# Local attention: rounded parts for the Wo product, norm rows on VectorE, a shorter key buffer, and new orders of work

### Which function is being tuned?

```python
def layer(x, wqkv, qs, ks, wo, lg, lb, w1, b1, w2, b2):
    q, k, v = split(shift_token(x) @ wqkv)      # 8 heads of 64
    q, k = l2norm(q) * qs, l2norm(k) * ks
    q, k = rotary_xpos(q, k)
    o = local_attention(q, k, v)                # windows of 64, looks at its own and the one before
    x = x + o @ wo                              # (n, 512) @ (512, 128)
    h = layernorm(shift_token(x)) * lg + lb
    a, g = split(h @ w1 + b1)                   # 341 each
    return x + (a * gelu(g)) @ w2 + b2

x = x + 0.5 * F(layernorm(x))                   # F: layer 0, then layer 1
x = x + causal_attention(layernorm(x))
x = x + 0.5 * F(layernorm(x))
```

### Which lines change?

The Wo weights and the attention output O are each held as a rounded high part and a rounded rest, and the Wo product becomes three rounded products for each of its four head pairs. ACT writes the high part of O from PSUM and DVE writes the rest from PSUM and the high part; before, DVE copied O once. `OT` had two slots and the parts have one. `KT` holds two chunks instead of a whole batch (512 columns and the 64 of the window before). ACT and POOL prepare `WOH` and `WOL` once at the start, out of a staging area inside `P`. `ln_rows` moves from POOL to DVE, with the factor first copied into two PSUM columns. `ROTA`, the order of every engine in `local`, and the unrolled ends are new; the lag of the MLP's first stages falls from 5 to 4 and that of the centring from 4 to 3.

```diff
 ROTA = [
-    [("K0", 0), ("P3", 2), ("O1", 2), ("S2", 1)],
-    [("V0", 0), ("S1", 1), ("V1", 0)],
-    [("K1", 0), ("CE", 4)],
-    [("Q0", 0), ("NR", 0), ("W2", 5), ("RS", 4)],
-    [("LT", 0), ("Q1", 0), ("S0", 1), ("VA", 4)],
-    [("TQ1", 1), ("P1", 2), ("G1", 5), ("S3", 1)],
-    [("TK0", 1), ("TK1", 1), ("G2", 5), ("WO", 2)],
-    [("TQ0", 1), ("P0", 2), ("P2", 2), ("O0", 2), ("YT", 5)],
+    [("RS", 4), ("TQ0", 1), ("TQ1", 1), ("S2", 1)],
+    [("K1", 0), ("NR", 0), ("CE", 3)],
+    [("YT", 5), ("P2", 2), ("S3", 1)],
+    [("P0", 2), ("Q1", 0), ("G2", 4), ("WO", 2)],
+    [("W2", 5), ("Q0", 0), ("G1", 4)],
+    [("LT", 0), ("P1", 2), ("P3", 2), ("O0", 2), ("V0", 0)],
+    [("TK0", 1), ("TK1", 1), ("S0", 1), ("O1", 2), ("VA", 3)],
+    [("K0", 0), ("S1", 1), ("V1", 0)],
 ]
...
-    KT = sb("KT", [NPAIR, WIN + SEQ])
+    KT = sb("KT", [NPAIR, WIN + 2 * CH])
-    OT = sb("OT", [2, NPAIR, CH])
+    OTH = sb("OTH", [NPAIR, CH], F32R)
+    OTL = sb("OTL", [NPAIR, CH], F32R)
-    WO = sb("WO", [DEPTH, NPAIR, 128])
+    WOH = sb("WOH", [DEPTH, NPAIR, 128], F32R)
+    WOL = sb("WOL", [DEPTH, NPAIR, 128], F32R)
...
         def wo(t):
...
             for p in range(NPAIR):
-                ins = pe.matmul(PS[:, b, 0:CH], WO[:, wl, p, :], OT[:, s, p, :], start=(p == 0), stop=(p == NPAIR - 1))
+                pe.matmul(PS[:, b, 0:CH], WOH[:, wl, p, :], OTH[:, p, :], start=(p == 0), stop=False)
+                pe.matmul(PS[:, b, 0:CH], WOL[:, wl, p, :], OTH[:, p, :], start=False, stop=False)
+                ins = pe.matmul(PS[:, b, 0:CH], WOH[:, wl, p, :], OTL[:, p, :], start=False, stop=(p == NPAIR - 1))
...
+        def ln_scale(t):
...
+            on.wait_ge(ln_rstd, outer(t))
+            vacant(on, "LT", t)
+            dve.tensor_copy(PS[:, bank["LT"], CH:CH + TPC], MV[:, m:m + 2, 1]).then_inc(ln_scaled, 1)
+
+        def ln_rows(t):
...
+            for i in range(TPC):
+                factor = PS[:, bank["LT"], CH + i:CH + i + 1].broadcast_to([128, 128])
+                ins = dve.scalar_tensor_tensor(XN[:, i, :], X[:, n + i, :], MV[:, m + i, 0:1], factor, ALU.subtract,
+                                               ALU.mult)
+            ins.then_inc(ln_out, 1)
...
-        def copy_o(t, i):
-            on.wait_ge(wo_mm, t - 1)
...
-            dve.tensor_copy(OT[:, t % 2, :, 128 * i:128 * i + 128],
-                            PS[:, bank[f"O{i}"], :].rearrange("p (n k) -> p n k", n=NPAIR)).then_inc(o_copied, 1)
+        def rest_of_o(t, i):
+            on.wait_ge(o_hi, TPC * t + i + 1)
+            dve.tensor_tensor(OTL[:, :, 128 * i:128 * i + 128],
+                              PS[:, bank[f"O{i}"], :].rearrange("p (n k) -> p n k", n=NPAIR),
+                              OTH[:, :, 128 * i:128 * i + 128].bitcast(F32), ALU.subtract).then_inc(o_copied, 1)
...
         def copy_k(t, i):
...
-            act.copy(KT[:, :, m:m + 128], PS[:, bank[f"TK{i}"], :].rearrange("p (n t) -> p n t", n=NPAIR)).then_inc(
-                k_copied, 1)
+            if i == 1 and t % CPB == 1:
+                act.copy(KT[:, :, 0:WIN], keys[:, :, 128 - WIN:128])
+            act.copy(KT[:, :, m:m + 128], keys).then_inc(k_copied, 1)
...
+        def split_o(t, i):
+            on.wait_ge(wo_mm, t)
+            on.wait_ge(valued, TPC * t + i + 1)
+            act.copy(OTH[:, :, 128 * i:128 * i + 128],
+                     PS[:, bank[f"O{i}"], :].rearrange("p (n k) -> p n k", n=NPAIR)).then_inc(o_hi, 1)
...
-        def ln_rows(t):
...
-            for i in range(TPC):
-                ins = pool.tensor_scalar(XN[:, i, :], X[:, n + i, :], MV[:, m + i, 0:1], MV[:, m + i, 1:2],
-                                        ALU.subtract, ALU.mult)
-            ins.then_inc(ln_out, 1)
```

The order of POOL in `local` stands here for the rest of the new orders:

```diff
         def local(start, end):
             for s in range(start + FIRST, end + LAGS - LAST):
-                row_rstd(s - 5)
-                ln_root(s)
-                ln_rows(s)
-                scale_p(s - 2, 0)
+                rotate_add(s - 1, 0, K)
+                rotate_add(s - 1, 0, Q)
+                rest_of_yc(s - 4)
+                rotate_add(s - 1, 1, K)
+                rest_of_hn(s - 5)
+                scale_p(s - 2, 0)
+                rotate_add(s - 1, 1, Q)
+                normalise_qk(s - 1, 0, K)
+                ln_root(s)
+                normalise_qk(s - 1, 1, K)
+                row_rstd(s - 4)
+                scale_p(s - 2, 1)
                 rest_of_y(s, 0)
                 rest_of_y(s, 1)
-                scale_p(s - 2, 1)
+                normalise_qk(s - 1, 0, Q)
+                normalise_qk(s - 1, 1, Q)
                 scale_p(s - 2, 2)
                 scale_p(s - 2, 3)
-                rotate_add(s, 0, K)
-                rest_of_hn(s - 5)
-                rest_of_yc(s - 4)
-                rotate_add(s, 0, Q)
-                rotate_add(s, 1, Q)
-                rotate_add(s, 1, K)
-                normalise_qk(s, 0, Q)
-                normalise_qk(s, 1, Q)
-                normalise_qk(s, 0, K)
-                normalise_qk(s, 1, K)
```

More of the change, by code:

```diff
@@ L254, in build_program @@
                       [rows_of[4], rows_of[7]]]
-    PF = [big[:, k * SEQ:(k + 1) * SEQ] for big in (bigq, bigo) for k in range(2)]
+    PF = [big[:, k * SEQ:(k + 1) * SEQ] for big in (bigq, bigp) for k in range(2)]
     WA = T1[:, 0, 0:3 * 128].rearrange("p (k m) -> p k m", k=3)
@@ L518, in scores @@
                         at = slice(64 * x, 64 * x + 64)
-                        k, m = within(t, i) + WIN * w, 128 * i + WIN * w
+                        k, m = t % 2 * CH + 128 * i + WIN * w, 128 * i + WIN * w
                         ins = pe.matmul(PS[64 * w:64 * w + 64, bank[f"S{2 * i + x}"], 128 * p:128 * p + 128],
@@ L551, in wo @@
         def wo(t):
-            s, b, wl = t % 2, bank["WO"], layer(t) % 2
-            on.wait_ge(wrest_in, 26 * 16)
+            b, wl = bank["WO"], layer(t) % 2
+            on.wait_ge(wo_lo, 1)
             on.wait_ge(o_copied, TPC * (t + 1))
@@ L763, in first_steps @@
             values(0, 0)
+            scores(1, 1)
             values(0, 1)
-            scores(1, 0)
-            scores(1, 1)
+            project(2, 0, V)
+            project(2, 1, V)
+            wo(0)
             turn_ln(3)
-            wo(0)
-            project(2, 1, V)
-            turn(2, 0, Q)
+            turn(2, 0, K)
+            turn_p(1, 0)
+            turn_p(1, 1)
             project(3, 0, K)
             project(3, 0, Q)
-            turn(2, 0, K)
+            turn_p(1, 2)
@@ L787, in first_steps @@
             wo(1)
-            turn(3, 0, Q)
+            center(0)
+            project(3, 1, V)
+            var(0)
             turn_ln(4)
-            project(3, 1, V)
+            turn(3, 0, K)
+            turn_p(2, 0)
+            turn_rstd(0)
             project(4, 0, K)
             project(4, 0, Q)
-            turn(3, 0, K)
+            turn_p(2, 1)
+            turn(3, 0, Q)
+            turn(3, 1, K)
             project(4, 1, K)
             project(4, 1, Q)
-            turn(3, 1, K)
@@ L797, in first_steps @@
-            turn_p(2, 0)
-            turn_p(2, 1)
-            project(4, 0, V)
+            turn(3, 1, Q)
             turn_p(2, 2)
+            scores(3, 0)
             turn_p(2, 3)
-            turn(3, 1, Q)
+            scores(3, 1)
             values(2, 0)
             values(2, 1)
-            center(0)
-            scores(3, 0)
-            scores(3, 1)
+            gate_01(0)
+            gate_2_up_2(0)
+            project(4, 0, V)
+            center(1)
+            project(4, 1, V)
@@ L808, in first_steps @@
+            up_01(0)
+            var(1)
             wo(2)
-            var(0)
             turn_ln(5)
-            project(4, 1, V)
-            turn_rstd(0)
-            turn(4, 0, Q)
+            down(0)
             turn(4, 0, K)
+            turn_rstd(1)
             project(5, 0, K)
-            turn(4, 1, Q)
+            turn_p(3, 0)
             project(5, 0, Q)
             project(5, 1, K)
+            turn_p(3, 1)
+            turn_p(3, 2)
+            turn(4, 0, Q)
+            turn(4, 1, K)
@@ L857, in into_attention @@
+            project(TURN - 1, 1, K)
+            turn(TURN - 2, 1, K)
+            project(TURN - 1, 1, Q)
+            turn_p(TURN - 3, 1)
+            turn_p(TURN - 3, 2)
+            scores(TURN - 2, 0)
+            turn_p(TURN - 3, 3)
+            turn(TURN - 2, 1, Q)
+            turn_y(TURN - 6)
             values(TURN - 3, 0)
             values(TURN - 3, 1)
-            center(TURN - 5)
-            up_01(TURN - 6)
-            scores(TURN - 2, 0)
-            down(TURN - 6)
+            gate_01(TURN - 5)
@@ L863, in into_attention @@
+            project(TURN - 1, 0, V)
+            gate_2_up_2(TURN - 5)
             scores(TURN - 2, 1)
[L864 to L868 removed]
+            center(TURN - 4)
+            up_01(TURN - 5)
+            turn_p(TURN - 2, 0)
+            var(TURN - 4)
             project(TURN - 1, 1, V)
[L870 to L871 removed]
```

(430 more changed lines are left out.)

1643 lines of the change are left out of this document (749 added, 894 removed), and 118 rows, old and new, of tables (FIRST_USERS, LAST_USERS).

### Where does the old version spend its time?

One profiled execution on the slowest core, in us unless ns is written; L12 is line 12 of the kernel. 1 busy time (PEld: TensorE's weight loads), 2 busy tenths in 40 slices (PEclk: granted clock), 3 DMA queues, 4 the chain that ended last, 5 costly groups with the idle time before them and its releaser, 6 DMA issues.

```text
span 3001.5 us, 84232 instructions
## 1 busy us (share of the span) xinstructions
PE 2748.1 (92%) x30584; PEld 2292.0 (76%) x30584; DVE 2405.7 (80%) x6556; ACT 2438.3 (81%) x7552; POOL 2259.0 (75%) x2432
## 2 busy tenths in 40 slices
PE   5899999998999999998999899999998999999998
PEld 3777777777788888886767677777776888888887
DVE  6888888887888888885667888888887888888885
ACT  4888888888899999994333788888887999999996
POOL 6888888887788888871012988888887888888884
PEclk9999999999999999999999999999999999999999
DMA  3111011101111111110000111111111111111111
GB/s 91 47 39 30 21 28 23 28 21 34 25 28 30 28 25 28 26 25 7 6 6 6 28 25 30 26 24 25 24 25 31 26 32 30 35 32 35 30 35 26
DMA packets 63365, 84.19 MB, mean 28 GB/s; under 512 B 11714, under 2 KB 30316, under 8 KB 62828
## 3 DMA queue, kind: packets, MB, share of 16 engines
q1 hardware_dynamic: 62956, 78.82, 11.5%
HBM read 11.67 MB, written 4.19 MB: 5 GB/s over the span
## 4 chain that ended last, share of the span: by engine, by line
PE 36%; DVE 27%; ACT 17%; issue 10%; POOL 9%; DMA 0%; POOLq 0%; ACTq 0%; DVEq 0%; SPq 0%
DVE MX L1436 6%; PE PS L487 6%; DVE G L1503 5%; PE PS L489 5%; PE PS L488 5%; ACT PT L2557 5%; ACT G L2589 4%; PE PS L557 4%; DVE OT L1450 4%; PE PS L530 3%; POOL XN L3211 3%; PE PS L496 3%; ACT SQ L2511 2%; PE PS L724 2%; ACT KT L2517 2%
## 5 line engine op out<-in xcount | busy, mean ns | idle before, releaser
L2550 ACT ACTIVATE P<-PS,MX 128x128 f32<-128x128 f32 x2048 | 724.5, 379 | 71.7 <-DVE MX L1436 71.5
L3149 POOL TENSOR_TENSOR T<-T,SQ 128x512 f32<-128x512 f32 x512 | 657.1, 1285 | 155.6 <-DVE SQ L1401 150.2
L3157 POOL TENSOR_TENSOR T<-T,RN 128x512 f32<-128x512 f32 x512 | 518.2, 1043 | 126.7 <-DVE RN L1430 126.3
L3174 POOL TENSOR_TENSOR P<-P,RI 128x512 f32<-128x512 f32 x512 | 522.8, 1041 | 11.4 <-DVE RI L1442 11.0
L1382 DVE TENSOR_REDUCE SS<-SQ 128x8 f32<-128x512 f32 x512 | 338.0, 680 | 177.0 <-ACT SQ L2511 176.3
L2550 ACT ACTIVATION_READ_ACCUMULATOR P<-PS,MX 128x1 f32 x2048 | 445.6, 218 | 0.0
L487 PE MATMUL PS<-WH,YH 128*128 128x512 f32 x768 | 344.9, 449 | 34.2 <-POOL YL L3141 27.0
L1436 DVE TENSOR_REDUCE MX<-PS 128x4 f32<-128x512 f32 x512 | 349.6, 685 | 8.5 <-PE PS L520 4.7
L1393 DVE TENSOR_TENSOR T<-PS,TAB 128x512 f32<-128x512 f32 x512 | 349.0, 682 | 2.3 <-PE PS L496 1.7
L1401 DVE TENSOR_TENSOR SQ<-PS,TAB 128x512 f32<-128x512 f32 x512 | 348.5, 681 | 0.1
L2511 ACT ACTIVATE SQ<-PS 128x512 f32<-128x512 f32 x512 | 297.5, 609 | 45.9 <-PE PS L489 22.5
(11 more groups left out here) (122 smaller groups left out, 6606.2 us busy)
## 6 DMA issues: line engine op xcount, KB each, us to landing
VP<-VP SPq DMA_DIRECT2D x480, 128.0 KB, 2.3
out_dram<-X SPq DMA_DIRECT2D x32, 128.0 KB, 2.2
X<-in_L_attn_x_dram SPq DMA_DIRECT2D x7, 512.0 KB, 5.5
SG<-in_L_ffn_wqkv_dram SPq DMA_DIRECT2D x8, 384.0 KB, 3.3
SG<-in_L_ffn_w_dram SPq DMA_DIRECT2D x5, 341.0 KB, 3.4
VP<-in_table_dram SPq DMA_DIRECT2D x1, 1024.0 KB, 5.4
WO<-in_L_ffn_wo_dram SPq DMA_DIRECT2D x2, 256.0 KB
X<-in_L_attn_x_dram SPq DMA_DIRECT2D x2, 128.0 KB, 3.9
```

Of the source, the lines that this page charges most:

```text
L2550: ins = act.activation(P[:, g, p, :], PS[:, b, 128 * p:128 * p + 128], ACT.Exp, bias=MX[:, g, p:p + 1], accum_out=SM[:, g, p:p + 1])
L3149: pool.tensor_tensor(T1[:, k, :], T1[:, k, :], SQ[:, (2 * n + 1 - x) % 3, :], ALU.add).then_inc(added[x], 1)
L3157: pool.tensor_tensor(heads, heads, RN[:, t % 2, i, 8 * x:8 * x + 8].unsqueeze(2).broadcast_to([128, HEADS, DH]), ALU.mult).then_inc(scaled ...
L3174: pool.tensor_tensor(P[:, g], P[:, g], RI[:, g, :].unsqueeze(2).broadcast_to([128, NPAIR, 128]), ALU.mult).then_inc(p_scaled, 1)
```

### How long did it take before?

| | before |
|---|---|
| median of 3 runs | 2999.23 us |
| profiled execution, device time | 3003.54 us |
| its span | 3001.5 us |
| granted TensorE clock, mean | 0.99 of full |
| PE busy | 2748.1 us (92%) |
| DVE busy | 2405.7 us (80%) |
| ACT busy | 2438.3 us (81%) |
| POOL busy | 2259.0 us (75%) |
| chain that ended last | PE 36%, DVE 27%, ACT 17%, issue 10%, POOL 9% |

### What did the forecast say?

It took ACT as the fullest engine, with steps of 19.8 and 20.5 us; 64 x 0.17 = 11 us plus 64 x 0.95 = 61 us, less a few us at the start, gave about 70 us, hence 2930 us, range 2865 to 2995.

### Did it help?

Faster: a run takes 4.9% less time than it did.

The changed kernel took 2852.61 us (median of four runs, 2850.79 to 2853.92) against 3000.48 us for the kernel before in the same comparison: ratio 0.9507, 95% interval 0.949 to 0.9523. That is 148 us less.

A forecast was written before the change was run, and what follows sets the result against it.

The forecast's parts named there:

- A layer-0 step has no full engine and is set by a chain; a layer-1 step is near PE's limit: F blocks before the change: layer-0 step 21.45 us, PE 19.7 us busy; layer-1 step 19.97 us, PE 96% busy.
- The Wo product falls by 0.4 us a step on PE, from 1.83 to 1.4 us: PE, each F step: twelve rounded products of 256 columns take 1.4 us instead of 1.83 us, sparing 0.4 us.
- ACT becomes the fullest engine and PE's gain can't be cashed in full: F steps: two copies of O, 0.49 us each, make ACT fullest, so the shorter product pays only in part.
- A layer-1 step of 19.8 us and a layer-0 step of 20.5 us: Expected F steps after the change, saving 64 x 0.17 = 11 us and 64 x 0.95 = 61 us.
- ACT's floors: ACT's expected work per F step after the change: about 19.1 us in layer 1, 19.5 us in layer 0.
- POOL loses 1.58 us of norm rows, which stand on the chain of each layer-0 step: Layer-0 steps: 1.58 us of norm rows leave POOL and the chain; DVE takes up an estimated 0.7 us.
- A few us lost at the start, and no term for the ends: Kernel start: preparing Wo costs a few us; the attention between the F blocks stays.
- The strongest way to the other side: F steps: ACT waits at O's crossings; steps 20.7 and 21.3 us, end about 3035 us; chance of slower 0.17.

### Why was the prediction wrong in its size?

**The main cause of the gain is the new orders of work.** With the bank table, the lags, the buffers and the orders changed, and both the Wo product and the norm rows as before, the kernel took 2885.9 us: 115 of the 148 us. Two of the buffer changes were also run in the old orders, the short key buffer together with the rounded Wo product and the deeper norm statistics together with the norm rows' move, and the kernel took 3037.5 and 2985.0 us there; so the orders, with their bank table and lags, are what is left to carry the gain. The norm rows' move adds 32 us on top (2885.9 to 2854.1 us), and the rounded Wo product nothing that can be measured (2854.1 to 2852.6 us).

What the orders did shows in the chain of the kernel before, from 303 us:

```profile
303.59 0.72 POOL RV L3187
...
304.41 0.71 POOL MV L3202
...
306.79 0.46 POOL VP L3168
307.25 1.01 POOL P L3174
308.25 0.38 POOL YL L3141
308.68 0.50 PE PS L487
```

POOL's order put two square roots, the norm rows (1.58 us, between the second and third line here), a fill and a scaling of P ahead of the rounding rest `YL`, for which PE's next projection waited: 5.1 us from the first of them to PE. (The fill comes in one step of four; the roots and the rows stand on the chain of the next step again.) The loop then went through PE, ACT and DVE back to POOL, and ACT waited at four places in it, about 2.5 us a step. The new order of POOL puts other work between a chunk's root and its `YL`, so that the turn, the copy and the rounding of that chunk pass meanwhile on the other engines, and it lets POOL's additions and scalings of q and k trail one step behind; that these two do it is my reading of the orders, and what was measured is all orders together. With the orders alone PE is busy for 19.4 us of a layer-0 step of 20.04 us and 19.1 us of a layer-1 step of 19.56 us. With the whole change ACT is busy for 19.4 of 19.62 us and 19.1 of 19.47 us, and hardly waits.

**Point by point.** A layer-0 step is one of the 32 in each F with the outer layernorm, a layer-1 step one without it.

- *A layer-0 step has no full engine and is set by a chain; a layer-1 step is near PE's limit.* Right: reordering alone took 1.41 us from the former (21.45 to 20.04 us) and 0.45 us from the latter (20.01 to 19.56 us). (DVE's work of a layer-1 step is 16.9 us by the row read, not 17.0.)
- *The Wo product falls by 0.4 us a step on PE, from 1.83 to 1.4 us.* Too much. The 1.83 us runs to the end of the last product, while 1.4 us is twelve distances between starts. Measured from the first start to PE's next instruction it fell from 1.81 to 1.51 us, by 0.30 us.
- *ACT becomes the fullest engine and PE's gain can't be cashed in full.* Right, and stronger than said: with the price on ACT paid, none of it was left. A float32 Wo product alone, with ACT's copies of O kept, made the kernel 28 us longer (2880.9 us); taking these copies off ACT as well gave 27 us back (2854.1 us). One more copy on ACT cost its full 0.47 us a step (2909.0 us in all).
- *A layer-1 step of 19.8 us and a layer-0 step of 20.5 us.* This is the step that failed. They came to 19.47 and 19.62 us. I had set ACT's floors at 19.1 and 19.5 us, and they were right: ACT's measured work was 19.1 and 19.4 us. But I then added 0.7 and 1.0 us of waiting that no row supported, and the waiting left was 0.4 and 0.2 us. I had priced only what the diff moves between engines; the order of each queue, which is most of the diff, got no term of its own.
- *POOL loses 1.58 us of norm rows, which stand on the chain of each layer-0 step.* They stood there, but 1.58 us was not what their move was worth. In the old order it shortened the step by 0.68 us: the factor (0.17 us) and the rows (0.61 us) on DVE took their place on the chain. In the new orders it was worth 0.47 us (20.04 to 19.57 us).
- *A few us lost at the start, and no term for the ends.* Wrong: the stage by which the steps are timed (`y1_low`, the first sum behind the Wo product) ran 4.1 us earlier for the first time, and the new unrolled ends around the attention brought 14.9 and 8.5 us. Those and the last 3.7 us are 31 us of the gain, less 2.9 us by which the attention itself grew.
- *The strongest way to the other side: O's way across ACT and DVE with one slot makes the step longer.* It didn't happen in the changed kernel. Put into the old orders, together with the short key buffer, the Wo part did end on the other side, at 3037.5 us, but with steps only 0.07 us longer; most of that loss lies in the ends.

The predicted gain was 70 us and the real one 148 us, with the time 12 us below the lower end of the range. Of the 152.5 us between the two profiled executions 124.1 us lie in the steps, where the prediction had 72 us, and 28.4 us outside them, where it had a loss of a few us.

What the limit is now: ACT and PE together. In a layer-1 step 0.30 us more on PE (the float32 product) cost 0.29 us and 0.48 us more on ACT (one more copy) cost 0.47 us, both in full; in a layer-0 step the same two cost 0.16 and 0.47 us, so there ACT comes first. With the float32 product in, taking the 0.96 us of copies of O off ACT gave back only 0.2 us a step (19.77 to 19.57 us). Not tried was taking work off ACT with the shorter product kept on PE, nor off both at once, nor which of the new orders (of POOL, ACT, DVE or PE) or of the lags carries the 115 us; they hold together through one bank table and were only run as a whole.

Of the 19.47 us of a layer-1 step, two loads of ACT's function tables (for Exp and for Gelu) take 2.6 us. Timeline of ACT, after, from 1000 us:

```profile
1000.40 1.12 ACT L2621 CAST OTH<-PS 128x512 fp32r<-128x512 f32 x2
1001.54 1.28 ACT L2658 ACT_TABLE_LOAD   x1
1002.84 1.20 ACT L2658 ACTIVATE G<-PS,COLS 128x256 f32<-128x256 f32 x3
```

The casts end at 1001.52 us and the Gelu starts at 1002.84 us, so a switch costs 1.32 us from end to start. The Trainium skill, "ScalarE: Activation LUTs", section "What ACT_TABLE_LOAD costs", has about 1283 ns for the load itself, which this trace bears out, and a drain of about 1380 ns more for every switch, which it doesn't; here the measurement decides.

### What carries over to other kernels?

When a step has no full engine, price the order of the queues before the work that moves between them: find what stands in each queue ahead of the instruction that the fullest engine waits for. The floor of the step is the busy time of the fullest engine, and here the new orders with both moves came within 0.4 us of it (19.1 of 19.47 us); a forecast's range should reach down to that floor. Work taken off one nearly full engine and paid for on another can be worth nothing, as 28 us gained and 27 us paid show. To find the limit, add work to each nearly full engine in turn and not to the suspected one alone: here ACT's addition came through in full, and in the layer-1 step so did PE's. And compare two forms of an operation between the same two points, start to start or start to end.

### What did the runs show of the hardware?

A float32 product of 256 columns took 3.6 times the time of a rounded one: it shows as two matmuls whose starts lie 0.216 us apart, 0.43 us in all, against 0.119 us between the starts of rounded ones. The Trainium skill, "FP8 and Floating Point Precision", section "TensorE Precision Notes", has four passes through the array for true float32, and the trace comes near that. The Wo product as three rounded ones undercut the float32 one by a sixth (1.51 against 1.81 us to PE's next start).
